# Folding Wq and Wk into one matrix in a decoder layer's self-attention, with per-group waits on cross weights and two PE blocks exchanged

**Trace summary.** How to read it: one execution, slowest core, us unless ns; L and a number is a source line. 1 busy time by engine, 2 the same in 40 slices (tenths; PEclk the granted TensorE clock), 3 DMA queues, 4 the chain that set the end, 5 groups by cost and what they waited for, 6 DMA issues and landing times.

```text
span 598.9 us, 11015 instructions
## 1 busy us (share of the span) xinstructions
PE 537.2 (90%) x3469; PEld 426.0 (71%) x3469; DVE 416.1 (69%) x996; ACT 331.2 (55%) x680; POOL 263.6 (44%) x328
## 2 busy tenths in 40 slices
PE   7899999999999999999999896998999999999300
PEld 6768888898888888788988684566677477667200
DVE  3685776787687677667876874788768764558683
ACT  3567676777767776777767532442432534443033
POOL 2123523434252444325242421002777777778673
PEclk9999999999999999999999998998999999999755
DMA  6034342233234113422321403900223352665552
GB/s 208 30 68 117 108 122 63 81 106 104 50 98 132 50 55 112 122 56 93 102 75 46 147 10 129 297 13 11 57 56 106 131 162 83 189 195 184 186 191 88
DMA packets 62149, 63.41 MB, mean 106 GB/s; under 512 B 11809, under 2 KB 48930, under 8 KB 61858
## 3 DMA queue, kind: packets, MB, share of 16 engines
q1 hardware_dynamic: 58096, 55.37, 30.2%
q0 software_dynamic: 3584, 7.58, 4.5%
q10 hardware_dynamic: 434, 0.02, 0.0%
HBM read 36.85 MB, written 26.08 MB: 105 GB/s over the span
## 4 chain that ended last, share of the span: by engine, by line
PE 76%; DVE 10%; ACT 5%; issue 3%; DMA 2%; POOL 2%; SPq 0%; POOLq 0%; ACTq 0%; DVEq 0%
PE PS L1519 17%; PE PS L1571 10%; PE PS L1549 9%; PE PS L1833 8%; PE PS L1855 7%; PE PS L1559 6%; PE PS L1746 4%; PE PS L1756 4%; PE PS L1612 2%; DVE pc L1332 2%; ACT shared L867 2%; DMA wheadsT<-in_W_K 1%; PE PS L1590 1%; PE PS L1603 1%; PE PS L1619 1%
## 5 line engine op out<-in xcount | busy, mean ns | idle before, releaser
L741 POOL TENSOR_TENSOR pn<-pc,crcp 128x1024 f32<-128x1024 f32 x64 | 78.5, 1247 | 144.1 <-DVE crcp L1130 144.1
L1006 ACT ACTIVATE shared<-PS,b1T 128x512 f32<-128x512 f32 x88 | 60.5, 687 | 86.0 <-PE PS L1746 49.8
L776 POOL DMA_INDIRECT shared<-table,idx x56 | 55.5, 991 | 64.6 <-DVE idx L1339 48.2
L1549 PE MATMUL PS<-shared,x1T 128*128 128x512 f32 (+1 forms) x192 | 72.5, 513 | 1.3 <-ACT x1T L882 1.0
L786 POOL DMA_INDIRECT spread<-pn,idx x56 | 61.3, 1094 | 17.1 <-issue 16.2
L1116 DVE TENSOR_REDUCE cmax<-PS 128x16 f32<-128x1232 f32 x32 | 46.1, 1441 | 27.2 <-PE PS L1549 26.6
L844 ACT ACTIVATE shared<-PS 128x308 f32<-128x308 f32 x120 | 47.6, 434 | 30.1 <-PE PS L1519 30.0
L1127 DVE TENSOR_REDUCE csum<-pc 128x16 f32<-128x1232 f32 x32 | 45.8, 1432 | 23.0 <-ACT pc L856 23.0
L1549 PEld LDWEIGHTS PS<-shared,x1T 128*128 128x128 f32 x192 | 34.9, 189 | 37.7 <-issue 35.3
L1833 PE MATMUL PS<-pT,w 128*128 128x512 f32 x112 | 53.6, 611 | 3.3 <-ACT pT L1001 3.3
L844 ACT ACTIVATE pT<-PS 128x512 f32<-128x512 f32 (+2 forms) x97 | 44.1, 526 | 20.6 <-PE PS L1559 20.5
(11 more groups left out here) (191 smaller groups left out, 1196.8 us busy)
## 6 DMA issues: line engine op xcount, KB each, us to landing
spread<-zeros SPq DMA_DIRECT2D x112, 128.0 KB, 1.8
shared<-spread SPq DMA_DIRECT2D x56, 256.0 KB, 4.1
xboth<-in_x SPq DMA_DIRECT2D x16, 256.0 KB, 2.6
w<-in_W SPq DMA_DIRECT2D x2, 1792.0 KB, 9.2
rest<-stage SPq DMA_DIRECT2D x56, 52.0 KB
table<-x SPq DMA_DIRECT2D x16, 128.0 KB, 1.9
fin<-table SPq DMA_DIRECT2D x1, 2048.0 KB, 19.7
out_x<-fin SPq DMA_DIRECT2D x8, 256.0 KB, 2.0
```

The lines of the kernel that those rows point to most:

```text
L741: i = pool.tensor_tensor(pn[:, e, at_pn:at_pn + HEADS * (b - a)].rearrange("p (h k) -> p h k", h=HEADS), pc[:, e, :].rearrange("p (h k) -> ...
L776: pool.indirect_dma_start(xg[:, e % 3, h, :], None, table, bass.IndirectOffsetOnAxis(ap=idx[:, e, h:h + 1], axis=0)).then_inc(gathered[e % ...
L1006: act.activation(hid[:, c, 512 * h:512 * h + 512], PS[:, HID_BANKS[k % len(HID_BANKS)], :], ACT.Gelu, bias=b1T[:, bias:bias + 1]).then_inc ...
L1549: i = pe.matmul(PS[:, n, 0:b - a], x1T[:, e, :], A[:, 2 * A_SLOT[phase] + e, a:b], start=True, stop=True)
```

**Timings so far.**

| what | value |
|---|---|
| runs, us | 601.22, 603.19, 598.22 (median 601.22) |
| profiled execution | 600.97 us, of which the span from first to last instruction is 598.9 us |
| busy share of the span | PE 90%, PEld 71%, DVE 69%, ACT 55%, POOL 44% |
| chain that ended last, share by engine | PE 76%, DVE 10%, ACT 5%, issue 3%, DMA 2%, POOL 2% |
| mean granted TensorE clock | 0.960 (1.0 is the level of 2.4 GHz, 0.5 that of 1.2 GHz) |
| stages | set-up and step -1 to about 29 us, steps 0 to 16 to about 372 us, then the experts |

**Task.**

```
x = layernorm(x + self_attention(x))         # one head of 128: Q = x Wq' + bq, K = x Wk' + bk, V = x Wv' + bv
                                             # softmax(Q K' / 8) V, then Wo' and bo
x = layernorm(x + cross_attention(x, ctx))   # 16 heads of 64 over 77 context keys
x = layernorm(x + experts(x))                # 8 experts, each takes its 1024 best of 4096 tokens, gelu MLP 128-512-128
```

**Patch.** The products of the two weight matrices and of the biases are made once at the start (`fold_queries`, four matmuls and three ScalarE copies). In each step one projection x (Wq'Wk) takes the place of two; `self_scores` multiplies it with the transposed x itself, and k is no longer made or copied. The bias of the keys now comes as a 129th column of the value projection: GpSimd adds a constant to it (`key_bias`), and VectorE adds the sum to each row of the scores while it takes the row's minimum (two TENSOR_SCALAR with an accumulated minimum, in place in PSUM, where one TENSOR_REDUCE stood). Since `self_scores` now reads the x buffer, SyncE's load of the next x waits for it too. GpSimd divides in three instructions rather than two, with a signal after each; TensorE waits for each third before it transposes it, and in `cross_out` for each group's copy. The transposes of x2 stand behind `self_values`. In step -1 values are projected ahead of the scores, and six heads rather than four stand ahead of `self_transposes`.

```diff
+DIVIDED = [(0, 0, HEADS // 2, 0, KEYS_MAIN), (HEADS // 2 * KEYS_MAIN, HEADS // 2, HEADS // 2, 0, KEYS_MAIN),
+           (HEADS * KEYS_MAIN, 0, HEADS, KEYS_MAIN, KEYS)]
...
                     wait_apart(sp, full[bank_of(at, "V")], fills_before(at, "V") + 1, passed_sp)
+                    wait_apart(sp, self_full, 4 * (at.p + 1) + 1, passed_sp)
                     wait_apart(sp, xbo_done, at.p + 2, passed_sp)
...
+                def key_bias():
+
+                    ring_wait_copied(pool, at, "V")
+                    pool.tensor_tensor(skey[:, :], vs[:, :, P:P + 1].rearrange("p e a -> p (e a)"),
+                                       bqk[:, 1:2].to_broadcast([P, 2]), ALU.add).then_inc(skey_done, 1)
...
-                    for at_pn, a, b in ((0, 0, KEYS_MAIN), (HEADS * KEYS_MAIN, KEYS_MAIN, KEYS)):
-                        i = pool.tensor_tensor(
...
-                    i.then_inc(pn_done, 1)
+                    for at_pn, h, n, a, b in DIVIDED:
+                        pool.tensor_tensor(
+                            pn[:, e, at_pn:at_pn + n * (b - a)].rearrange("p (h k) -> p h k", h=n),
+                            pc[:, e, :].rearrange("p (h k) -> p h k", h=HEADS)[:, h:h + n, a:b],
+                            crcp[:, e, h:h + n].unsqueeze(2).to_broadcast([P, n, b - a]), ALU.mult).then_inc(pn_done, 1)
...
+                if prep:
+                    key_bias()
                 if cross:
                     divided(0)
...
                     act.activation(qT[:, :, :].rearrange("p e t -> p (e t)"), bank("QK")[:, 0:2 * P], ACT.Identity,
-                                   bias=bq[:, 0:1], scale=SELF_SCALE)
-                    act.activation(kT[:, :, :].rearrange("p e t -> p (e t)"), bank("QK")[:, 2 * P:4 * P], ACT.Identity,
-                                   bias=bcol[:, 1:2]).then_inc(free[bank_of(at, "QK")], 1)
+                                   bias=bqk[:, 0:1], scale=SELF_SCALE).then_inc(free[bank_of(at, "QK")], 1)
...
                 def self_min():
                     wait(dve, self_full, 4 * (p + 1) + 1)
-                    dve.tensor_reduce(smin[:, :], small[:, 0:2 * P].rearrange("p (e k) -> p e k", e=2), AX.X,
-                                      ALU.min).then_inc(smin_done, 1)
+                    wait(dve, skey_done, p + 2)
+                    for e in range(2):
+                        i = dve.tensor_scalar(small[:, e * P:(e + 1) * P], small[:, e * P:(e + 1) * P], skey[:, e:e + 1],
+                                              None, ALU.add, ALU.min, accum_out=smin[:, e:e + 1])
+                    i.then_inc(smin_done, 1)
...
                 def cross_pT(q, e):
-                    wait(pe, pn_done, 2 * q + e + 1)
                     for g, (a, b) in enumerate(GROUPS):
                         name = ("P2T", e, g)
                         bank = unit(name)
+                        wait(pe, pn_done, 3 * (2 * q + e) + g + 1)
...
-                    ring_wait_copied(pe, at, ("P2T", e, 2))
-                    if e == 0:
-                        wait(pe, rest_in[parity], 32 * (nth + 1 - parity))
                     for c in range(CH):
+                        if c % 4 == 0:
+                            ring_wait_copied(pe, at, ("P2T", e, c // 4))
+                        if c == 8 and e == 0:
+                            wait(pe, rest_in[parity], 32 * (nth + 1 - parity))
...
-                    for j in range(2):
-                        i = pe.matmul(bank[:, j * 2 * P:(j + 1) * 2 * P], wT[:, j, :],
-                                      xT[1 - parity].rearrange("p e t -> p (e t)"), start=True, stop=True)
-                    done(i, "QK")
+                    done(pe.matmul(bank[:, 0:2 * P], wqk[:, :], xT[1 - parity].rearrange("p e t -> p (e t)"),
+                                   start=True, stop=True), "QK")
...
+            def fold_queries():
+
+                pe.wait_ge(self_in, 16)
+                pe.wait_ge(small_in, 16 * 2)
+                pe.matmul(small[:, 0:P], wT[:, 0, :], wT[:, 1, :], start=True, stop=True)
+                pe.matmul(small[:, P:P + 1], wT[:, 1, :], bcol[:, 0:1], start=True, stop=True)
...
+            fold_queries()
             attention_steps(pe, step)
```

More of the change, by code:

```diff
@@ L263, in decoder_layer @@
         qT = sb("qT", [P, 2, P])
-        kT = sb("kT", [P, 2, P])
-        vs = sb("vs", [P, 2, P])
+        vs = sb("vs", [P, 2, P + 1])
+        skey = sb("skey", [P, 2])
         smin = sb("smin", [P, 2])
@@ L494, in setup_copy @@
             if kind == "fold":
-                copy(wvo[:, :, :].rearrange("p a b -> p (a b)"), src[:, 0:2 * P], 1.0)
+                copy(wvo[:, :, 0:P], src[:, 0:2 * P].rearrange("p (a b) -> p a b", a=2), 1.0)
             else:
@@ L918, in step @@
                     set_up_units(0, N_FIRST)
+                    own_values_copy()
                     self_exp()
-                    own_values_copy()
-                    heads_copy(range(0, 4))
+                    heads_copy(range(0, 6))
                     self_pT()
-                    heads_copy(range(4, 8))
+                    heads_copy(range(6, 8))
                     set_up_units(N_FIRST, N_FIRST + 3)
@@ L989, in step @@
                     act.activation(gates[:, 0:B - 4, :], gates[:, 0:B - 4, :], ACT.Exp).then_inc(g_exp, 1)
[L991 to L992 removed]
+            act.wait_ge(qk_full, 1)
+            act.activation(wqk[:, :], small[:, 0:P], ACT.Copy).then_inc(qk_done, 1)
+            act.activation(bqk[:, :], small[:, P:P + 2], ACT.Copy, scale=SELF_SCALE).then_inc(qk_done, 1)
+            act.activation(wvo[:, 0, P:P + 1], small[:, P + 2:P + 3], ACT.Copy, scale=SELF_SCALE).then_inc(qk_done, 1)
             attention_steps(act, step)
@@ L1589, in self_scores @@
                     for e in range(2):
-                        i = pe.matmul(small[:, e * P:(e + 1) * P], qT[:, e, :], kT[:, e, :], start=True, stop=True)
+                        i = pe.matmul(small[:, e * P:(e + 1) * P], qT[:, e, :], xT[1 - parity][:, e, :], start=True, stop=True)
                     i.then_inc(self_full, 1)
@@ L1602, in self_values @@
                     for e in range(2):
-                        i = pe.matmul(small[:, e * P:(e + 1) * P], pselfT[:, e, :], vs[:, e, :], start=True, stop=True)
+                        i = pe.matmul(small[:, e * P:(e + 1) * P], pselfT[:, e, :], vs[:, e, 0:P], start=True, stop=True)
                     i.then_inc(self_full, 1)
@@ L1618, in project_values @@
                     for e in range(2):
-                        i = pe.matmul(bank[:, e * P:(e + 1) * P], xT[1 - parity][:, e, :], wvo[:, 0, :], start=True, stop=True)
+                        i = pe.matmul(bank[:, e * (P + 1):(e + 1) * (P + 1)], xT[1 - parity][:, e, :], wvo[:, 0, :],
+                                      start=True, stop=True)
                     done(i, "V")
@@ L1637, in step @@
                     setup_wait_copied(pe, 1)
-                    heads(range(0, 4))
+                    heads(range(0, 6))
                     self_transposes()
-                    heads(range(4, 8))
+                    heads(range(6, 8))
                     self_values()
@@ L1700, in step @@
                     cross_pT(p, 0)
+                if prep and cross:
+                    self_values()
                 if post:
@@ L1706, in step @@
                     done(i, "x2T")
-                if prep and cross:
-                    self_values()
                 if ahead:
@@ L1733, in step @@
                     router(B - 4, B)
+            def fold_queries():
[3 more added lines that the diff above has]
+                pe.matmul(small[:, P:P + 1], wT[:, 1, :], bcol[:, 0:1], start=True, stop=True)
+                pe.matmul(small[:, P + 1:P + 2], bcol[:, 0:1].to_broadcast([P, P]), bcol[:, 1:2], start=True, stop=True)
+                pe.matmul(small[:, P + 2:P + 3], wT[:, 0, :], bcol[:, 1:2], start=True, stop=True).then_inc(qk_full, 1)
+            fold_queries()
             attention_steps(pe, step)
```

27 lines of the change are left out of this document (13 added, 14 removed).

**Predicted.** TensorE's full queue was taken to bound the loop, with VectorE's chain close behind. Gains of 3.9 us in the loop and 1.5 at the end, less 0.1 at the start, made 5.3: 600.97 to 595.7 us, range 592.6 to 599.2.

**Effect.** Run time went down by 0.92%.

Twenty executions of the changed kernel took 593.16 to 600.64 us, median **597.42**, against 602.45 (598.22 to 606.85) for twenty of the kernel before: a ratio of 0.9908, with a 95% interval of 0.9884 to 0.9933. The forecast was 595.7 in a range of 592.6 to 599.2. The time is inside it, 1.7 us above the forecast; the gain is 5.0 us by the medians, 0.8% to 0.9%, where 5.3 was forecast.

The account below looks back on a forecast made before the run.

Parts of the forecast that it names:

- D: Extra VectorE time a step for the row minimum in two instructions instead of one; 0.31 us, ends 0 and 0.73.
- six steps with rest values: Loop steps using `rest_values`, judged by step 6's margin of 0.53: 0.39 us gained each, 2.3 us together.
- steps 3, 7, 11: Loop steps with margin 0.82 at x1's transposes: the full 0.43 us gained each, 1.3 us together.
- steps 4, 8, 12: Loop steps with margin 0.45 at x1's transposes: 0.11 us gained each, 0.3 us together.
- steps 13, 14, 0: Steps where TensorE already waits: -0.1 us in step 13, 0 in step 14, 0.1 in step 0.
- end: Steps 15 and 16: cross weights handled by thirds let `cross_out` start earlier; 1.5 us gained, ends 0.9 and 1.8.
- start: Before step 0: added matmuls and copies fit a weight-DMA wait, but the minimum waits in step -1; 0.1 us lost (0 to 0.5).
- my own formula: Each loop step's gain is the smaller of 0.43 us and margin plus ScalarE relief minus hop (0.03) minus D.
- The finer waits: TensorE's waits on each third of the cross weights: no gain and no visible cost in the loop.
- The wait of VectorE on GpSimd: Sign of a wrong forecast: VectorE waiting for GpSimd ahead of the row minimum; no size given.
- TensorE's bound everywhere: Rival: the minimum costs next to nothing (D near 0.1), nearly every step gains 0.43; 594.0 us, chance 0.2.
- D of 0.49 and its 597.9: Rival: the two halves of VectorE's minimum don't overlap, twelve steps lose 0.18 more each; 597.9 us, chance 0.18.

Follow-up runs that it names:

- eight fillers: The changed kernel with eight more fp32 matmuls of ones while TensorE waits at the start; median 596.03 us, ratio 0.9865 to the kernel before.
- one reduction: The changed kernel with VectorE's minimum pair put back to one TENSOR_REDUCE, the key-bias sum still made but not added; median 596.70 us.
- second profile: For the change, the changed kernel run once more with no edit, for another profile; 597.34 us.
- without the row term: The changed kernel without the 129th column, GpSimd's addition and the bias products at the start, with one TENSOR_REDUCE; 594.72 us, ratio 0.9847 to the kernel before.

**Why the prediction was right, and where it was not.**

| step of the prediction | forecast | measured |
|---|---|---|
| D | 0.31 | 0.20 |
| six steps with rest values | 2.3 | 1.7 |
| steps 3, 7, 11 | 1.3 | 1.2 |
| steps 4, 8, 12 | 0.3 | 0.34 |
| steps 13, 14, 0 | 0.0 | 0.04 + 0.25 + 0.20 = 0.5 |
| end | 1.5 (0.9 to 1.8) | 0.98 at full clock, -0.2 in the first profile |
| start | -0.1 (0 to -0.5) | -2.5; from the first product with W_K +0.1 at full clock (eight fillers), -3.2 and -2.7 at half |

**The loop** came out at 3.74 of 3.9, by the mechanism forecast: a cap of 0.43, and margins of one chain. That the sum is so near is luck. The pair itself took 0.61 (208.13 to 208.74) where I had 0.62; the term that I mis-sized is the accumulator read of 0.09 in the open, which is hidden. With D at 0.20 my own formula gives 4.8: 2.6 for the six steps, 1.3, 0.7, and 0.2 for 13, 14 and 0. That 3.74 came has two reasons. In the six steps the margin of step 6 had to stand for steps 1, 5 and 9, which I hadn't read. Steps 1, 5 and 9 got 0.27 each, 2, 6 and 10 0.30. Step 6 itself loses 0.05 where the second of its last heads waits for the bank of L1151 (done at 177.36, the head's weights loaded from 177.42, head at 177.47) and 0.08 at the first transposes of the step, which the finer waits cost:

```profile
177.08 0.28 DVE L1151 TENSOR_TENSOR r<-PS,x 128x128 f32<-128x128 f32 x1
...
177.42 0.19 PEld L1537 LDWEIGHTS PS<-cT_hi,heads_hi 128*128 128x128 f32 x1
...
177.47 0.35 PE L1537 MATMUL PS<-cT_hi,heads_hi 128*128 128x308 f32 x1
```

With one reduction the six get 0.09 back of the 0.14 to the cap: 0.14 in steps 1, 5 and 9, 0.04 in 2, 6 and 10. In step 8 margin, hop and the measured D leave 0.45 - 0.03 - 0.20 = 0.22, and 0.12 came: a wait at x1's transposes costs the hop and the restart, 1.01 from there to the next step instead of 0.93.

**The finer waits** are the step that failed in its reasoning, not in the sum. I cost them at nothing in the loop because TensorE never waited there before. But the projection taken out was what covered the copies ahead of `cross_out(1)`: without the thirds 1.2 us go. Nor are they free: they cost 0.08 at the first transposes in six of the steps. I asked that question of x2, whose exchange keeps 2.3 us, and not of the copies.

**The end**: counted from the start of step 15, the transposes of step 16 begin 0.62 and the copies 0.64 earlier than before in the second profile (forecast 0.4 and 0.6), although the transposes have to let the router's matmuls through (until 359.29). What failed is the start of `cross_out`, 1.00 earlier and not 1.5, 1.81 behind its transposes and not 1.2. I had it start behind the first of three copies. But its output goes into the PSUM bank that the second group's transposes filled (in `units_of` both fall on bank 1, and in the change its first product waits for `ring_free0` and `ring_free1`). So it starts at 360.95, behind the second copy, which ends at 360.90; the second row is that copy alone, in a narrower view:

```profile
359.81 1.36 ACT L859 ACTIVATE pT<-PS 128x512 f32<-128x512 f32 x3 [4.56 <-PE PS L1577]
...
360.31 0.59 ACT L859 ACTIVATE pT<-PS 128x512 f32<-128x512 f32 x1
```

Only the third copy is out of the way, and the gain is 0.98, near the lower end.

**The start** was mis-sized by 2.4 us. I priced instructions and left out the clock, which fell in six of seven profiles of this start as written. At full clock (the profile with eight fillers) it is as long as before, 19.69 against 19.75, so the price of the instructions was about right. The wait of VectorE on GpSimd, one of my signs of being wrong, shows there, in step -1, and in no step of the loop. Of the rivals, TensorE's bound everywhere is what the kernel becomes without the row term (steps 306.8, 5.8 us below before); D of 0.49 and its 597.9 comes near the median by another cause.

**Open:** in the first profiles 3.7 - 2.5 - 0.2 leaves the change 1.0 us ahead at the gates' transposes. Another 1.9 lie behind them, in the experts, which it doesn't touch (227.4 and 225.5 us, in the second profiles 226.3 and 227.4). The medians' 5.0 has to be read with the mean granted clock of each execution, which averages 0.954 in 85 of the kernel before and 0.955 in 26 of the change. Medians by clock:

| mean granted clock | before | after |
|---|---|---|
| 0.948 to 0.952 | 605.7 (17 executions) | 598.5 (9) |
| 0.953 to 0.957 | 602.7 (18) | 596.8 (9) |
| 0.958 and more | 600.7 (35) | 595.2 (7) |

The time follows the clock, and the two profiled executions before (600.97 at 0.960, 600.72 at 0.958) were of the best row. On average the kernel before loses as much to the clock as the change does, so that the 2.5 us at the start don't come off the medians, which I hadn't foreseen: that the total agrees with the forecast is in part luck too. Loop, end and start at full clock make 3.74 + 0.98 + 0.1 = 4.8 of the 5.0. Where the kernel before loses the clock in executions without a profile, and why the start of the change loses it, stays open, as does why at equal clock the difference is 5.5 to 7.2.

**What to carry to other kernels.**

Before work is taken out of a full queue, list what becomes ready while it runs, for every wait behind it: here a matmul of 0.43 us covered two waits, and without the two edits that cover them anew only 0.9 of 3.7 us would have come. A finer wait helps only as far as nothing else holds the same instruction, here the bank for its output. A term that is constant along the softmax row needn't be computed, however cheaply. Where executions spread by 7 us, compare step lengths from the trace, which repeat to 0.05, and times at the same granted clock.

**What the runs showed of the hardware.**

- Two accumulating instructions of 128 PSUM elements start 0.26 apart although each is recorded with 0.35, and the 0.14 accumulator read hides behind the next instruction (the change, step 8).
- The granted clock fell to its lower level for about 10 us at the start (0.55 and 0.53 from 10 to 21 us in the two profiles of the change), in executions whose instructions on TensorE were the same as in one where it did not (1.00, one reduction); the 308-column head matmuls then followed each other every 0.26 us instead of 0.14.
